# Summing a fifth of the edge messages of a graph network with plain float32 matmuls

## The chip, the cores and the metric

The kernel runs on one core of one Trainium2 chip. The metric is the device time of one execution in microseconds. Engines are TensorE (matmuls; its weight loads are listed apart), VectorE, ScalarE, GpSimd and SyncE (which only starts transfers here).

## The reference, cut to what matters

Two graph networks run one after the other on 3125 nodes with 64 values each and 100,000 edges sorted by target. The change lies in the second one, in its power iterations:

```python
for l in range(2):                                   # layers
    h = layernorm(x); scores -> w (one weight per edge and head, a softmax over the edges of a source)
    A = 0.85 * w
    Z = broadcast(h)                                 # (nodes, 2 heads, 64)
    for _ in range(3):                               # power iterations
        msg = A[:, :, None] * Z[dst]                 # a row for every edge
        Z = segment_sum(msg, src) + 0.15 * h         # summed over the edges of a source
    x = Z.reshape(nodes, 128) @ W_o + x
```

Everything is float32 in the reference.

## The kernel before, in words

Nodes are cut into 25 tiles of 128. Edges are sorted into blocks by the tile of their source and the tile of their target, and each block is padded to two chunks of 128 edges, so a tile of sources has SC = 50 chunks. Gathering and summing over edges are matmuls with one-hot matrices, which an earlier part of the kernel writes to memory as 8-bit floats.

`spread_sums` (line 2026 on) does one power iteration: for each tile of sources and each chunk it gathers the rows of Z of the chunk's targets, multiplies them by the edge weights, and sums them into the chunk's sources. It is called six times, three times in each of two layers, with a short VectorE phase between calls (`mix`, lines 901 to 911). In the first call of a layer (`first`) both heads share the 64 columns of h, so 64 columns are gathered, and two columns of weight sums are added to the 128 of the messages: GW = 130. In the other two calls 128 columns are gathered and GW = 128.

A call handles chunks in units of SU = 10, so NS = 5 units for a tile. A unit goes through these steps, each on one engine:

- SyncE loads the one-hot matrices of a tile, 800 KB of targets and 800 KB of sources, two tiles ahead at most.
- `gather` (TensorE, line 2070): 30 matmuls, 3 for each chunk, since the table Z is held as three bfloat16 parts. They add up in PSUM (`gps`, two buffers), which holds the rows in full precision.
- `weigh` (VectorE, line 2099, and a small copy at line 2096 in the first call): the gathered rows times the weights, into `gw`, which has a place for each of the five units.
- `highest` (ScalarE, line 2130): copies `gw` into `halves` as reduced-precision float32 (`float32r`), the high part.
- `lowest` (VectorE, line 2104): `gw` minus the high part, the low part, next to it in `halves` (two buffers).
- `widen` (ScalarE, line 2123): the one-hot matrix of the sources, from 8-bit floats to float32r, into `wide` (two buffers).
- `total` (TensorE, line 2081): 10 matmuls, one for each chunk, with `wide` as the weights and both parts beside each other as the moving columns: 256 (260) columns, which add up in `aps` over all five units of the tile.
- `keep` (VectorE, lines 2111 and 2113, once for a tile): adds the sums of the high and of the low part into `acc`.

The order on each engine is written out by `skewed`, which gives each step a lead in units. In step k TensorE does `gather` of unit k+3 and then `total` of unit k; VectorE does `weigh` of unit k+1, `lowest` of unit k and, where unit k-1 ended a tile, `keep` for it; ScalarE does `highest` of unit k and `widen` of unit k. Units are counted on across tiles. The waits are on counters: `gather` of unit u waits for `weigh` of unit u-2 (its PSUM buffer), `highest` and `widen` of unit u for `total` of unit u-2 (their buffers), `lowest` for `highest`, `total` for `lowest` and `widen`, `keep` for the tile's last `total`.

Plain float32 matmuls, with neither operand marked as float32r, stand elsewhere in the kernel: in the scores (line 217, 256 columns) and in the dense layers (lines 2438, 2439 and 2441, 64 columns). Line 616 sums with float32r operands over 32 to 96 columns.

Of the kernel before, what the change touches and what calls it, by code (L numbers as in the profile page):

```python
# [4 lines left out]
F32 = mybir.dt.float32  # L5
# [43 lines left out]
def after(eng, sem, t, per, off, apart=False):  # L49

    if isinstance(t, int):
        if t * per + off > 0:
            eng.wait_ge(sem, t * per + off)
    elif apart:
        wait_value(eng, sem, t * per + off)
    else:
        eng.wait_ge(sem, t * per + off)
# [74 lines left out]
def gnn_program(nc, x_in, src_in, dst_in, attr_in, type_in, W1, b1, W2, b2, rel, ln_g, ln_b,  # L132
# [27 lines left out]
    with top:  # L160
# [1631 lines left out]
        def fast_path():  # L1792
# [233 lines left out]
            def spread_sums(name, first, table, weights, acc):  # L2026

                F, GW = (D, 2 * D + 2) if first else (2 * D, 2 * D)
                SU = 10
                NS = SC // SU  # L2030
                with ExitStack() as ctx:
                    ot = sb(name + "_ot", [T, 2, 2, SC * T], F8, ctx)
                    gw = sb(name + "_gw", [T, NS, SU, GW], F32, ctx)
                    halves = sb(name + "_halves", [T, 2, SU, 2, GW], FR, ctx)
                    wide = sb(name + "_wide", [T, 2, SU, T], FR, ctx)
                    gps = ctx.enter_context(nc.psum_tensor(name + "_gps", [T, 2, 12, 2 * D], F32))
                    aps = ctx.enter_context(nc.psum_tensor(name + "_aps", [T, 2, 512], F32))
                    sem = lambda n: take_sem(ctx, f"{name}_{n}")
                    targets_in = [sem(f"targets_in{i}") for i in range(2)]
                    sources_in = [sem(f"sources_in{i}") for i in range(2)]  # L2040
                    gathered, weighted, high, low, widened, summed, first_half, added = map(
                        sem, ["gathered", "weighted", "high", "low", "widened", "summed", "first_half", "added"])
                    block = ctx.enter_context(nc.Block())

                    def unit(eng, sem, t, n, i, off=1):
                        after(eng, sem, t, 2 * NS, NS * n + i + off, eng is not nc.vector)

                    @block.sync
                    def _(sp):
                        def body(t, tiles):  # L2050
                            for n in tiles:
                                g = bass.ds(t * 2 + n, 1)
                                after(sp, gathered, t, 2 * NS, NS * (n - 1), True)
                                sp.dma_start(ot[:, n, 0, :].bitcast(U8),
                                             onehots8[ODT, g, :, :].rearrange("a p w -> (a p) w")).then_inc(targets_in[n], 16)
                                after(sp, widened, t, 2 * NS, NS * (n - 1), True)
                                sp.dma_start(ot[:, n, 1, :].bitcast(U8),
                                             onehots8[OS, g, :, :].rearrange("a p w -> (a p) w")).then_inc(sources_in[n], 16)
                        tile_pairs(sp, body)

                    @block.tensor
                    def _(pe):
                        def gather(t, n, i):
                            if i == 0:
                                after(pe, targets_in[n], t, 16, 16, True)
                            unit(pe, weighted, t, n, i, -1)
                            for j in range(SU):
                                c = SU * i + j
                                for part in range(3):
                                    last = nc.tensor.matmul(gps[:, (NS * n + i) % 2, j, 0:F], ot[:, n, 0, c * T:(c + 1) * T],  # L2070
                                                            table[:, c // BCH, part, :], start=(part == 0), stop=(part == 2),
                                                            skip_group_check=True)
                            last.then_inc(gathered, 1)

                        def total(t, n, i):
                            unit(pe, widened, t, n, i)
                            unit(pe, low, t, n, i)
                            if i == 0:
                                after(pe, added, t, 2, n - 1, True)
                            for j in range(SU):  # L2080
                                last = nc.tensor.matmul(aps[:, n, 0:2 * GW], wide[:, (NS * n + i) % 2, j, :],  # L2081
                                                        halves[:, (NS * n + i) % 2, j, :, :].rearrange("p k w -> p (k w)"),
                                                        start=(i == j == 0), stop=(i == NS - 1 and j == SU - 1), skip_group_check=True)
                            last.then_inc(summed, 1)
                        skewed(pe, NS, [(3, gather), (0, total)])

                    @block.vector
                    def _(dve):
                        def weigh(t, n, i):
                            b = (NS * n + i) % 2  # L2090
                            unit(dve, gathered, t, n, i)
                            unit(dve, low, t, n, i, 1 - NS)
                            g, o = gps[:, b, 0:SU, 0:F], gw[:, i, :, :]
                            w = weights[:, bass.ds(t * 2 + n, 1), SU * i:SU * i + SU, :].rearrange("p a c h -> p (a c) h")
                            if first:
                                nc.vector.tensor_scalar(o[:, :, 2 * D:2 * D + 2], w, 1.0, None, ALU.mult)
                            heads = o[:, :, 0:2 * D].rearrange("p c (h d) -> p c h d", h=H)
                            g = g.unsqueeze(2).to_broadcast([T, SU, H, D]) if first else g.rearrange("p c (h d) -> p c h d", h=H)
                            nc.vector.tensor_tensor(heads, g, w.unsqueeze(3).to_broadcast([T, SU, H, D]), ALU.mult).then_inc(weighted, 1)  # L2099

                        def lowest(t, n, i):
                            b = (NS * n + i) % 2
                            unit(dve, high, t, n, i)
                            nc.vector.tensor_tensor(halves[:, b, :, 1, :], gw[:, i, :, :], halves[:, b, :, 0, :].bitcast(F32),  # L2104
                                                    ALU.subtract).then_inc(low, 1)

                        def keep(t, n, i):
                            if i == NS - 1:
                                unit(dve, summed, t, n, i)
                                a = acc[:, bass.ds(t * 2 + n, 1), 0:GW].rearrange("p a w -> p (a w)")  # L2110
                                nc.vector.tensor_scalar(a, aps[:, n, 0:GW], 1.0, None, ALU.mult).then_inc(first_half, 1)
                                after(dve, first_half, t, 2, n + 1)
                                nc.vector.tensor_tensor(a, a, aps[:, n, GW:2 * GW], ALU.add).then_inc(added, 1)
                        skewed(dve, NS, [(1, weigh), (0, lowest), (-1, keep)])

                    @block.scalar
                    def _(act):
                        def widen(t, n, i):
                            b = (NS * n + i) % 2
                            if i == 0:  # L2120
                                after(act, sources_in[n], t, 16, 16, True)
                            unit(act, summed, t, n, i, -1)
                            nc.scalar.activation(wide[:, b, :, :].rearrange("p c e -> p (c e)"), ot[:, n, 1, SU * i * T:SU * (i + 1) * T],  # L2123
                                                 ACT.Copy).then_inc(widened, 1)

                        def highest(t, n, i):
                            b = (NS * n + i) % 2
                            unit(act, weighted, t, n, i)
                            unit(act, summed, t, n, i, -1)
                            nc.scalar.activation(halves[:, b, :, 0, :], gw[:, i, :, :], ACT.Copy).then_inc(high, 1)  # L2130
                        skewed(act, NS, [(0, highest), (0, widen)])
# [374 lines left out]
```

## Time and profile before

| what | us |
|---|---|
| median of 3 runs | 5301.42 (5301.09 to 5317.44) |
| the profiled execution | 5298.21 |
| its span, from the first to the last instruction | 5296.5 |
| TensorE busy | 3467.4 |
| VectorE busy | 4506.1 |
| ScalarE busy | 3303.1 |
| `gather`, 22,500 matmuls | 1193.4 |
| `total`, 7,500 matmuls | 1074.2 |
| `weigh`, 750 instructions | 1112.8 |
| `lowest`, 750 instructions | 1115.5 |
| `highest` / `widen`, 750 each | 957.9 / 943.1 |

Busy times of an engine are sums over its instructions. A matmul's duration includes the time until its last column has come out, while the next one already streams, so the pace of matmuls is read from starts, not from durations. A row of the timeline merges instructions of one kind that follow one another: its start, the time from there to the end of the last, and their number.

### The profile page before, as it was taken

The page shows a single profiled execution, that of the slowest core. Times are in us where ns is not written, and L with a number is a line of the kernel's source. Part 1 is how long each engine was busy: PE and PEld are TensorE (multiplying, and loading weights), DVE is VectorE, ACT ScalarE, POOL GpSimd, SP SyncE. Part 2 cuts the span into 40 slices and gives each one's busy share as a digit, 9 for nine tenths or more (in the row PEclk, how much of TensorE's full clock was granted, in tenths as well). Part 3 has the DMA queues.
Part 4 walks back from the last instruction along what each step waited for, and adds up shares of the span by engine and source line. Part 5 has one row for each costly group of instructions (what it writes and reads, how often), then busy time and mean ns, then how long its engine had stood idle before and what let it go on. Part 6 is the DMA issues. An engine that isn't in the chain of part 4 may idle for free. (4 is left out here: it accounts for less than half of the span.)

```text
span 5296.5 us, 133785 instructions
## 1 busy us (share of the span) xinstructions
PE 3467.4 (65%) x51164; PEld 3121.4 (59%) x51179; DVE 4506.1 (85%) x5378; ACT 3303.1 (62%) x4520; POOL 160.0 (3%) x113
## 2 busy tenths in 40 slices
PE   1667587777942222688799799432225887997995
PEld 0566576664522221577799799212224776997994
DVE  4999688982148999999999999469999998998995
ACT  1999417772015656688688688245656885886883
POOL 0333200000000000000000000000000000000000
PEclk9666658888755555899899899555557998998996
DMA  1111265556403333332233233023332332332330
GB/s 34 57 54 59 98 265 217 228 231 222 155 0 119 124 117 105 106 106 98 94 112 104 94 111 105 0 97 114 122 119 94 106 111 81 112 111 84 114 113 25
DMA packets 118932, 585.26 MB, mean 111 GB/s; under 512 B 21746, under 2 KB 22770, under 8 KB 115564
## 3 DMA queue, kind: packets, MB, share of 16 engines
q1 hardware_dynamic: 104364, 501.02, 27.3%
q10 hardware_dynamic: 14400, 81.93, 3.8%
q8 instruction: 115, 1.88, 0.1%
q14 instruction: 53, 0.43, 0.0%
HBM read 479.37 MB, written 103.53 MB: 110 GB/s over the span
## 5 line engine op out<-in xcount | busy, mean ns | idle before, releaser
L2070 PE MATMUL f_l_spread_gps<-f__parts,f_l_spread_ot 128*128 128x128 bf16 (+1 forms) x22500 | 1193.4, 211 | 172.6 <-DMA f_l_spread_ot<-onehots 138.6
L2130 ACT ACTIVATE f_l_spread_halves<-f_l_spread_gw 128x1280 fp32r<-128x1280 f32 (+1 forms) x750 | 957.9, 1277 | 552.0 <-PE f_l_spread_aps L2081 331.5
L2070 PEld LDWEIGHTS f_l_spread_gps<-f__parts,f_l_spread_ot 128*128 128x128 fp8e4 x22500 | 1086.2, 98 | 238.2 <-DMA f_l_spread_ot<-onehots 139.6
L2081 PE MATMUL f_l_spread_aps<-f_l_spread_halves,f_l_spread_wide 128*128 128x256 f32 (+1 forms) x7500 | 1074.2, 289 | 117.1 <-DVE f_l_spread_halves L2104 116.2
L2099 DVE TENSOR_TENSOR f_l_spread_gw<-f_l_spread_gps,f__w_edge 128x1280 f32<-128x1280 f32 x750 | 1112.8, 1484 | 41.8 <-PE f_l_spread_gps L2070 41.3
L2104 DVE TENSOR_TENSOR f_l_spread_halves<-f_l_spread_gw,f_l_spread_halves 128x1280 fp32r<-128x1280 f32 (+1 forms) x750 | 1115.5, 1487 | 2.8 <-ACT f_l_spread_halves L2130 2.7
L2081 PEld LDWEIGHTS f_l_spread_aps<-f_l_spread_halves,f_l_spread_wide 128*128 128x128 f32 x7500 | 940.7, 189 | 142.8 <-issue 132.5
L2123 ACT ACTIVATE f_l_spread_wide<-f_l_spread_ot 128x1280 fp32r<-128x1280 fp8e4 x750 | 943.1, 1257 | 0.0
L2343 ACT ACTIVATE f_l_prod_a<-f_l_ot,f_l_shifted 128x128 bf16<-128x128 fp8e4 x2000 | 588.8, 386 | 381.1 <-DVE f_l_shifted L2253 381.1
L2004 ACT ACTIVATE f_out<-f_psT 128x1024 fp8e4<-128x1024 f32 (+1 forms) x350 | 306.7, 942 | 248.9 <-PE f_psT L1978 160.7
L1950 DVE TENSOR_TENSOR f_out<-iotab,f_lows 128x1024 fp8e4<-128x1024 bf16 (+1 forms) x350 | 365.4, 1102 | 6.2 <-DVE f_lows L1944 4.7
L2275 DVE TENSOR_TENSOR f_l_prod_d<-f_l_ot,f_l_shifted 128x1024 bf16<-128x1024 fp8e4 (+1 forms) x300 | 338.5, 1128 | 0.0
L1978 PE MATMUL f_psT<-ident,f_out 128*128 128x128 fp8e4 x2500 | 217.3, 242 | 134.6 <-ACT f_out L2004 124.6
L642 ACT ACTIVATE arranged<-sent 128x3600 bf16<-128x3600 bf16 x25 | 228.8, 9155 | 90.9 <-DVE sent L497 90.9
L1978 PEld LDWEIGHTS f_psT<-ident,f_out 128*128 128x128 fp8e4 x2500 | 172.6, 109 | 162.0 <-issue 142.5
L2198 PE MATMUL f_l_pick<-f__pick_dst,f_l_ot 128*128 128x6 bf16 x2500 | 73.8, 167 | 243.3 <-DVE f_l_val L2241 221.0
L593 PEld LDWEIGHTS psFields<-arranged,slot 128*128 128x128 bf16 x2400 | 155.9, 167 | 125.0 <-issue 117.5
L593 PE MATMUL psFields<-arranged,slot 128*128 128x75 bf16 x2400 | 159.9, 255 | 105.7 <-DVE slot L542 105.7
L2207 PE MATMUL f_l_pick<-f_l_stab,f_l_ot 128*128 128x6 bf16 x2500 | 73.9, 167 | 231.2 <-DMA f_l_ot<-onehots 165.0
L2198 PEld LDWEIGHTS f_l_pick<-f__pick_dst,f_l_ot 128*128 128x128 fp8e4 x2500 | 70.8, 104 | 247.6 <-issue 223.6
L2207 PEld LDWEIGHTS f_l_pick<-f_l_stab,f_l_ot 128*128 128x128 fp8e4 x2500 | 70.9, 104 | 234.2 <-issue 214.6
L2221 PE MATMUL f_l_upick<-f_l_mtab,f_l_ot 128*128 128x6 bf16 x2500 | 73.8, 167 | 176.3 <-DVE f_l_mtab L2304 176.3
(261 smaller groups left out, 4148.8 us busy)
## 6 DMA issues: line engine op xcount, KB each, us to landing
f_l_spread_ot<-onehots SPq DMA_DIRECT2D x300, 800.0 KB, 4.4
f_l_ot<-onehots SPq DMA_DIRECT2D x150, 800.0 KB, 5.8
onehots<-f_out ACTq DMA_DIRECT2D x100, 800.0 KB
f_ids<-f_id_dram SPq DMA_DIRECT2D x25, 1600.0 KB, 7.2
f_near_count<-edge_counts SPq DMA_DIRECT2D x50, 800.0 KB, 4.4
attr<-in_edge_attr SPq DMA_DIRECT2D x24, 1024.0 KB, 5.4
edge_counts<-f_count SPq DMA_DIRECT2D x25, 800.0 KB, 5.6
x<-in_x SPq DMA_DIRECT2D x1, 768.0 KB
```

Of the source, the lines that this page charges most:

```text
L593: last = nc.tensor.matmul(psF[:, t % 2, h * 3 * NT:(h + 1) * 3 * NT], slot[:, n, h * T:(h + 1) * T, c], arranged[:, t % 3, col, :], start= ...
L1950: last = nc.vector.tensor_tensor(out8[:, n, 2 + k, 8 * i * T:(8 * i + m) * T].rearrange("p (c e) -> p c e", e=T), iotab[:, :].unsqueeze(1) ...
L1978: last = nc.tensor.matmul(psT[:, k, c * T:(c + 1) * T], out8[:, n, 2 + k, o:o + T], ident8[:, :], start=True, stop=True, skip_group_check= ...
L2004: nc.scalar.activation(out8[:, n, k, 8 * i * T:(8 * i + m) * T], psT[:, k, 0:m * T], ACT.Copy, saturate=False).then_inc(copied, 1)
L2070: last = nc.tensor.matmul(gps[:, (NS * n + i) % 2, j, 0:F], ot[:, n, 0, c * T:(c + 1) * T], table[:, c // BCH, part, :], start=(part == 0) ...
L2081: last = nc.tensor.matmul(aps[:, n, 0:2 * GW], wide[:, (NS * n + i) % 2, j, :], halves[:, (NS * n + i) % 2, j, :, :].rearrange("p k w -> p ...
L2099: nc.vector.tensor_tensor(heads, g, w.unsqueeze(3).to_broadcast([T, SU, H, D]), ALU.mult).then_inc(weighted, 1)
L2104: nc.vector.tensor_tensor(halves[:, b, :, 1, :], gw[:, i, :, :], halves[:, b, :, 0, :].bitcast(F32), ALU.subtract).then_inc(low, 1)
L2123: nc.scalar.activation(wide[:, b, :, :].rearrange("p c e -> p (c e)"), ot[:, n, 1, SU * i * T:SU * (i + 1) * T], ACT.Copy).then_inc(widene ...
L2130: nc.scalar.activation(halves[:, b, :, 0, :], gw[:, i, :, :], ACT.Copy).then_inc(high, 1)
L2275: nc.vector.tensor_tensor(prod_d[:, D_MADE.index(k) % 2, 0:size_of(k), :, :], *factors(n, k), ALU.mult).then_inc(made_d, 1)
L2343: last = nc.scalar.activation(prod_a[:, a, j, h, :], ot[:, n, 1, c * T:(c + 1) * T], ACT.Copy, scale=shifted[:, n, c, h:h + 1])
```

## The change

With SPLIT = 4, units 0 to 3 of each tile are handled as before. Unit 4 has no `highest` and no `lowest`: its `total` multiplies the one-hot weights, read as plain float32, with `gw` itself, read as plain float32, over GW columns, and adds into the columns in which the high parts are summed. `total` of unit 4 waits for `weigh` instead of `lowest`, and `weigh` of unit 4 waits for the `total` of the tile before instead of its `lowest`, since that is now what last reads `gw`. The counters of the low parts count four units a tile (`halved`). The last matmul over both parts no longer ends the accumulation; the last plain one does.

```diff
+                SPLIT = NS - 1
...
+                    def halved(eng, sem, t, n, i, off=1):
+                        after(eng, sem, t, 2 * SPLIT, SPLIT * n + i + off, eng is not nc.vector)
...
                         def total(t, n, i):
                             unit(pe, widened, t, n, i)
-                            unit(pe, low, t, n, i)
+                            if i < SPLIT:
+                                halved(pe, low, t, n, i)
+                            else:
+                                unit(pe, weighted, t, n, i)
                             if i == 0:
                                 after(pe, added, t, 2, n - 1, True)
                             for j in range(SU):
-                                last = nc.tensor.matmul(aps[:, n, 0:2 * GW], wide[:, (NS * n + i) % 2, j, :],
-                                                        halves[:, (NS * n + i) % 2, j, :, :].rearrange("p k w -> p (k w)"),
-                                                        start=(i == j == 0), stop=(i == NS - 1 and j == SU - 1), skip_group_check=True)
+                                w = wide[:, (NS * n + i) % 2, j, :]
+                                if i < SPLIT:
+                                    last = nc.tensor.matmul(aps[:, n, 0:2 * GW], w,
+                                                            halves[:, (NS * n + i) % 2, j, :, :].rearrange("p k w -> p (k w)"),
+                                                            start=(i == j == 0), stop=False, skip_group_check=True)
+                                else:
+                                    last = nc.tensor.matmul(aps[:, n, 0:GW], w.bitcast(F32), gw[:, i, j, :], start=False,
+                                                            stop=(j == SU - 1), skip_group_check=True)
...
                         def weigh(t, n, i):
                             b = (NS * n + i) % 2
                             unit(dve, gathered, t, n, i)
-                            unit(dve, low, t, n, i, 1 - NS)
+                            if i < SPLIT:
+                                halved(dve, low, t, n, i, 1 - SPLIT)
+                            else:
+                                unit(dve, summed, t, n, i, 1 - NS)
...
                         def lowest(t, n, i):
+                            if i >= SPLIT:
+                                return
                             b = (NS * n + i) % 2
-                            unit(dve, high, t, n, i)
+                            halved(dve, high, t, n, i)
...
                         def highest(t, n, i):
+                            if i >= SPLIT:
+                                return
```

## Rows read from the trace of the kernel before

**Rows 1.** The page: busy time of each engine, and tenths in 40 slices.

```profile
PE 3467.4 (65%) x51164; PEld 3121.4 (59%) x51179; DVE 4506.1 (85%) x5378; ACT 3303.1 (62%) x4520; POOL 160.0 (3%) x113
...
DVE  4999688982148999999999999469999998998995
...
PEclk9666658888755555899899899555557998998996
```

**Rows 2.** Windows: busy us of each engine, granted clock; a 64-column and a 128-column iteration.

```profile
2146.00:2520.00 374.00, 305.51 (x4970) 272.53 (x4970) 371.23 (x419) 301.78 (x247) 0.00 (x0) 1.00 0.32 107
2555.00:2921.00 366.00, 364.66 (x4977) 359.12 (x4978) 360.78 (x296) 300.78 (x248) 0.00 (x0) 0.99 0.32 109
```

**Rows 3.** Waits: 2200 to 2500 us (first), 2600 to 2900 us (second).

```profile
PE f_l_spread_aps L2081 <- DVE f_l_spread_halves L2104: 41.5, 100, 0.6
...
ACT f_l_spread_halves L2130 <- PE f_l_spread_aps L2081: 50.6, 103, 0.5
```

**Rows 4.** Timeline (start, us, engine, line), a 128-column iteration.

```profile
3239.46 1.49 DVE L2099 TENSOR_TENSOR f_l_spread_gw<-f_l_spread_gps,f__w_edge 128x1280 f32<-128x1280 f32 x1
...
3240.87 1.48 DVE L2104 TENSOR_TENSOR f_l_spread_halves<-f_l_spread_gw,f_l_spread_halves 128x1280 fp32r<-128x1280 f32 x1
...
3241.47 1.85 PE L2070 MATMUL f_l_spread_gps<-f__parts,f_l_spread_ot 128*128 128x128 bf16 x30
...
3243.12 1.43 PE L2081 MATMUL f_l_spread_aps<-f_l_spread_halves,f_l_spread_wide 128*128 128x256 f32 x10
...
3244.39 1.85 PE L2070 MATMUL f_l_spread_gps<-f__parts,f_l_spread_ot 128*128 128x128 bf16 x30
...
3253.51 0.29 DVE L2111 TENSOR_SCALAR f__acc<-f_l_spread_aps 128x128 f32 x1
...
3254.13 1.49 DVE L2099 TENSOR_TENSOR f_l_spread_gw<-f_l_spread_gps,f__w_edge 128x1280 f32<-128x1280 f32 x1
```

**Rows 5.** The timeline of a 64-column iteration; the last row is its form's mean.

```profile
2299.91 1.48 DVE L2099 TENSOR_TENSOR f_l_spread_gw<-f_l_spread_gps,f__w_edge 128x1280 f32<-128x1280 f32 x1
...
2301.31 1.50 DVE L2104 TENSOR_TENSOR f_l_spread_halves<-f_l_spread_gw,f_l_spread_halves 128x1300 fp32r<-128x1300 f32 x1
...
2304.83 1.50 DVE L2104 TENSOR_TENSOR f_l_spread_halves<-f_l_spread_gw,f_l_spread_halves 128x1300 fp32r<-128x1300 f32 x1
...
2305.06 1.03 PE L2070 MATMUL f_l_spread_gps<-f__parts,f_l_spread_ot 128*128 128x64 bf16 x30 [0.47 <-DVE f_l_spread_gw L2099]
...
2306.33 1.49 DVE L2099 TENSOR_TENSOR f_l_spread_gw<-f_l_spread_gps,f__w_edge 128x1280 f32<-128x1280 f32 x1
...
2306.48 1.44 PE L2081 MATMUL f_l_spread_aps<-f_l_spread_halves,f_l_spread_wide 128*128 128x260 f32 x10 [0.39 <-DVE f_l_spread_halves L2104]
...
2315.03 1.48 DVE L2099 TENSOR_TENSOR f_l_spread_gw<-f_l_spread_gps,f__w_edge 128x1280 f32<-128x1280 f32 x1
...
L2070 PE MATMUL f_l_spread_gps<-f__parts,f_l_spread_ot 128*128 128x64 bf16 x7500 | 261.4, 193 | 61.5 <-DMA f_l_spread_ot<-onehots 27.5 <-DVE f_l_spread_gw L2099 25.6
```

**Rows 6.** Float32 matmuls elsewhere: ns min/median/max of a line; stretches of the timeline.

```profile
L2439 PE MATMUL f_layer_ps<-w_sums,f_sums_T x100: 275/421/473, 1318.0 to 1487.1; 128*128 128x64 f32 x100
...
1318.31 0.39 PE L2441 MATMUL f_layer_ps<-w_sums,attr_T 128*128 128x64 f32 x2
...
L616 PE MATMUL psNodes<-attr_nodes,attr_halves x880: 259/275/429, 151.7 to 595.1; 128*128 128x96 f32 x135, 128*128 128x64 f32 x21, 128*128 128x32 f32 x20
...
534.79 3.31 PE L616 MATMUL psNodes<-attr_nodes,attr_halves 128*128 128x32 f32 x28
...
L217 PE MATMUL rel_psW<-wr,rel_tT x8: 627/627/787, 14.1 to 21.7; 64*125 64x256 f32 x8
...
20.23 2.07 PE L217 MATMUL rel_psW<-wr,rel_tT 64*125 64x256 f32 x4
...
1525.28 1.22 PE L217 MATMUL f_l_score_psW<-wht,f_l_score_tT 64*128 64x256 f32 x2
```

**Rows 7.** Windows as in rows 2, over plain float32 matmuls.

```profile
1322.00:1325.50 3.50, 3.50 (x15) 3.03 (x14) 0.00 (x0) 0.00 (x0) 0.00 (x0) 0.50 0.00 0
...
1525.00:1530.00 5.00, 3.08 (x6) 1.18 (x6) 0.95 (x3) 1.01 (x4) 0.00 (x0) 0.50 0.00 0
...
1318.00:1319.90 1.90, 1.90 (x13) 1.63 (x12) 0.00 (x0) 0.00 (x0) 0.00 (x0) 0.98 0.00 0
```

## The prediction, made before the changed kernel ran

> **What bounds the kernel now.** I read the page first: VectorE is busy for 85% of the span and TensorE for 65%, and in the second half both stand at 9 tenths with TensorE's granted clock at 8 to 9 tenths [rows 1]. The changed code runs in six stretches of that half, one per power iteration. The windows view gives them [rows 2]: an iteration that gathers 64 columns (the first of each layer) takes about 374 us, with VectorE busy for 371 of them and TensorE for 306; one that gathers 128 columns takes about 366 us, with TensorE busy for 365, VectorE for 361, ScalarE for 301. There are two of the first kind and four of the second, some 2210 us in all, at a clock of 0.99 to 1.00.
>
> Next the waits, since two engines look full at once. In 300 us of a 64-column iteration TensorE waits 41.5 us for VectorE's low parts, so VectorE sets the pace; in 300 us of a 128-column iteration nobody but ScalarE waits [rows 3]. The timeline shows why [rows 4]. TensorE: ten summing matmuls from 3243.12 to 3244.39 (1.27 us), thirty gathering ones from 3241.47 to 3243.12 (1.65 us), so 2.92 us per unit and 14.64 per tile of five units. VectorE: from one multiply at 3239.46 to that of five units later at 3254.13, 14.67 us, made of ten passes at 1.40 us and two short copies of 0.62 us together. So here the two are equally long, and whichever gets longer work sets the new pace. In a 64-column iteration a tile takes 15.12 us (2299.91 to 2315.03), all VectorE [rows 5].
>
> **What the change takes away.** In unit 4 of each tile one subtraction on VectorE (1.40 us to the next start with 128 columns, 1.50 less the 0.08 that the small copy ahead of the next multiply takes, so 1.42, with 130) and one ScalarE copy (about 1.27 us). ScalarE has slack in both kinds [rows 2, 3], so its copy is worth nothing by itself. VectorE's tile falls to 13.27 us and 13.70 us.
>
> **What it adds.** Ten matmuls over 256 (260) columns, whose operands are marked as reduced-precision float32, become ten plain float32 ones over 128 (130) columns. The trace of before has plain float32 elsewhere: line 2439 issues 25 matmuls in each of two layers and shows 100 records, and as many weight loads [rows 6]. So a plain one is two pairs of a load and a matmul: twenty pairs in place of ten. The length of a pair:
> - Load: line 616 holds float32 weights and streams only 32 columns; 28 of them take 3.31 us, less a last one's 0.26, over 27 gaps: 113 ns [rows 6]. That is the load, for 32 columns at 2.4 GHz are 13 ns.
> - Stream: line 217 is plain over 256 columns. Two take 1.22 us, the last alone 0.63, so the first gap is 0.59; four take 2.07, so the two gaps after it are (2.07 - 0.63 - 0.59) / 2 = 0.425 us [rows 6]. That is 512 columns at 1.2 GHz, the level at which the 0.59 was taken [rows 7]. Each half streams its columns twice: 128 columns are 256/2.4 = 107 ns at the full clock.
> - Together: today's summing matmul has the same kind of load and the same 107 ns of stream (256 columns once), and ten take 1.27 us, which with some 0.09 for the first is 0.118 each. A plain pair over 64 columns at the full clock is 0.39 - 0.275 = 0.115 us [rows 6]. So load and stream lie over each other, and I take the row with the same stream, 0.1175 us; ends 0.112 and 0.22 (load and stream one after the other).
>
> The block grows by 10 x 0.1175 = 1.175 us, from 1.27 to about 2.45.
>
> [...]
>
> **128 columns.** TensorE's tile becomes 14.64 + 1.175 = 15.81 us against VectorE's 13.27, so TensorE alone is the bound. Does it stall? Its one new dependence is late news of unit 4: VectorE's two copies wait for the sum, behind them the next multiply waits, and for that TensorE's fourth gather. From the end of the plain block TensorE has a gather, a sum and so 2.92 us before it needs that multiply; VectorE needs 0.1 + 0.62 + 1.48 = 2.20. Covered; if not, it would cost at most the 2.2. The wait of the multiply on the previous tile's sums is older by three units, and ScalarE's widening has lost a copy ahead of it. Each iteration: 25 x 1.175 = 29.4 us. In its last tile some 0.8 us come back, since the last sum waits no longer for a subtraction (estimate). Four: 4 x 28.6 = +114 us.
>
> **64 columns.** TensorE's work per tile is 5 gathers of about 0.87 (thirty take 1.03, the last one alone 0.19, so 29 gaps of 0.029), 4 x 1.28 and 2.46, so 11.9 us, below VectorE's 13.70 [rows 5]. VectorE would gain 1.42 us a tile if it never waited. But it does, at the copies of the finished sum. Count from the start of the subtraction of unit 3: the multiply of the next tile's unit 0 starts at 1.50 and ends at 2.98, that of unit 1 starts at 2.98, the subtraction of unit 0 at 4.38, and VectorE is free for the copies at 5.80. TensorE starts the gather of unit 2 only when the multiply of unit 0 is done, at 3.1 (0.14 after it, as at 2305.06), the plain block behind it at 4.0, and it ends 1.44 + 1.175 = 2.6 later, at 6.6. The copies start at 6.7, 0.9 late. Today nothing waits there, for the block is half as long and sits behind an earlier subtraction. Net gain 1.42 - 0.9 = 0.5 us, with 0.55 taken since the 0.1 of wake-ups is rough: 25 x 0.55 x 2 = -27 us. Ends: 0 and 1.42, so 0 to -71 us.
>
> DMAs are the same in number and size; SyncE's waits are for gathers and widenings, both kept. Mixing steps between iterations are untouched.
>
> **Sum.** The profiled execution took 5298.2 us (span 5296.5, 1.7 around it). 5298.2 + 114 - 27 = 5385, slower by 1.6%. The median of the three runs, 5301.4, is 3 us above that execution, so I say 5386.
>
> **Rivals.**
> 1. VectorE keeps its saving. If the copies in a 64-column iteration find the sum ready, they give back 71 and not 27 us: 5342. For it: VectorE is the bound there, and TensorE has 68 us of idle time [rows 2]. Against: that idle time lies ahead of the block and can't be used, since the gather in front of it waits for VectorE. 10%.
> 2. [...] 6%.
> 3. The clock falls. In the dense layers, where TensorE does plain float32 over 64 columns and is busy all the time, it went from 1.00 to 0.50 and stayed there [rows 7]. If each plain block ran at 0.50, it would be 2.4 us longer in 150 tiles: 5386 + 360 = 5746, less if it falls now and then. Against: around the changed blocks stand 13 us a tile of the matmuls under which the clock stays at 0.99 to 1.00 today [rows 2]. 5%.
> 4. Faster. If a plain matmul over two full operands is one record and not two, the block stays at 1.27 us. Then 128-column iterations stay at TensorE's 14.64 us, and 64-column ones gain VectorE's 1.42 us: 5298 - 71 = 5227. It turns at the point where the block's growth costs 100 tiles what 50 gain, 0.5 us or 12 pairs. For it: transposes of float32 (not the same operation) show one record. Against: line 2439 and line 217 have two each. 4%.
>
> **How the numbers follow.** The forecast as worked out has 75%. Its own bounds: a pair of 0.112 us takes off some 14 us, and none of VectorE's saving in the 64-column iterations adds 27; edges between the two kinds of matmul of 0.1 us a tile are 10 to 15 us. The first rival lies at 5342. So 5340 to 5430, which leaves out the rivals 2 to 4 and a little of the tails. Slower by over 0.3% (16 us, about what can be told from no change here): the forecast and the rivals 1 to 3, 95%; within 0.3%: 1%, if the block costs just what is given back; faster: 4%.
>
> **What would show it.** Line of the summing matmul: 6000 records of 256 or 260 columns and 3000 (not 1500) of 128 or 130; a plain block of twenty in 2.6 us with its tail; gathers still at 1.65 us. The subtraction x600. 128-column iterations of 395 us with VectorE busy for some 330 and waiting for gathers; 64-column ones of about 360 us with a wait of 0.9 us at the accumulator copy, 25 times. Wrong if the pair isn't near 0.115 us, if the clock row shows dips inside iterations, or if the 64-column iterations don't get shorter.

## The result and the profile after

The changed kernel takes 5383.7 us (median of 4 runs, 5382.2 to 5385.2) against 5305.4 for the kernel before (4 runs, 5301.1 to 5317.4), a ratio of 1.0144 (95% interval 1.0125 to 1.0162). It was forecast at 5386 us. The profiled execution took 5385.2 us with a span of 5383.3, 86.8 more than the span before.

The page of the changed kernel: busy time of each engine, tenths in 40 slices, and the groups of the changed steps (the lines have moved: `gather` is line 2074, `total` 2090 over both parts and 2094 plain, `weigh` 2114, `lowest` 2121, `highest` 2149).

```profile
PE 3616.0 (67%) x52678; PEld 3285.9 (61%) x52679; DVE 4325.7 (80%) x5228; ACT 3123.6 (58%) x4370; POOL 160.0 (3%) x113
...
DVE  4999688981149999998888888379998997887885
...
L2121 DVE TENSOR_TENSOR f_l_spread_halves<-f_l_spread_gw,f_l_spread_halves 128x1280 fp32r<-128x1280 f32 (+1 forms) x600 | 895.3, 1492 | 90.7 <-ACT f_l_spread_halves L2149 88.4
L2090 PE MATMUL f_l_spread_aps<-f_l_spread_halves,f_l_spread_wide 128*128 128x256 f32 (+1 forms) x6000 | 862.2, 290 | 70.4 <-DVE f_l_spread_halves L2121 70.4
L2094 PE MATMUL f_l_spread_aps<-f_l_spread_gw,f_l_spread_wide 128*128 128x128 f32 (+1 forms) x3000 | 372.1, 280 | 0.0
```

These answer to [rows 1]. VectorE has lost 180 us of work (4506 to 4326), ScalarE 180, and the program is longer by 78. The 1500 matmuls of unit 4 have become 3000 records.

Windows of one iteration of each kind (columns as in [rows 2], which they answer to; the first of 64 columns, the second of 128):

```profile
2153.00:2524.00 371.00, 327.99 (x5250) 302.42 (x5250) 345.74 (x400) 275.31 (x225) 0.00 (x0) 0.99 0.31 108
2550.00:2949.00 399.00, 394.89 (x5250) 389.80 (x5250) 335.19 (x276) 274.97 (x225) 0.00 (x0) 0.99 0.29 100
```

In the 128-column iteration TensorE is busy for 395 of 399 us and VectorE for 335: before, both were full. In the 64-column one both have gaps. (The windows are not cut at the same places as those of [rows 2]; how much longer an iteration is follows below.)

The timeline of a 128-column iteration, for [rows 4]: the plain blocks of two tiles, what follows the second one, and VectorE beside it.

```profile
2696.61 2.45 PE L2094 MATMUL f_l_spread_aps<-f_l_spread_gw,f_l_spread_wide 128*128 128x128 f32 x20
...
2710.61 1.85 PE L2074 MATMUL f_l_spread_gps<-f__parts,f_l_spread_ot 128*128 128x128 bf16 x30
...
2712.29 2.45 PE L2094 MATMUL f_l_spread_aps<-f_l_spread_gw,f_l_spread_wide 128*128 128x128 f32 x20
...
2714.58 1.84 PE L2074 MATMUL f_l_spread_gps<-f__parts,f_l_spread_ot 128*128 128x128 bf16 x30
...
2714.92 0.29 DVE L2128 TENSOR_SCALAR f__acc<-f_l_spread_aps 128x128 f32 x1 [1.26 <-PE f_l_spread_aps L2094]
```

A tile takes 15.68 us from block to block, 1.05 more than before (14.63 us as a mean of the iteration's tiles). The block is 2.29 us to the next gather, where the ten matmuls of before took 1.27. VectorE waits 1.26 us for it, and TensorE goes on with the next gather without a gap. VectorE's waits in 2600 to 2900 us (columns as in [rows 3]: us in total, times, longest) are these two, and none for a gather:

```profile
DVE f__acc L2128 <- PE f_l_spread_aps L2094: 23.7, 19, 1.3
DVE f_l_spread_halves L2121 <- ACT f_l_spread_halves L2149: 17.7, 19, 1.0
```

The timeline of a 64-column iteration, for [rows 5]: VectorE's steps and TensorE's around one plain block, and the copy one tile later.

```profile
2297.24 1.51 DVE L2121 TENSOR_TENSOR f_l_spread_halves<-f_l_spread_gw,f_l_spread_halves 128x1300 fp32r<-128x1300 f32 x1
...
2300.22 1.49 DVE L2114 TENSOR_TENSOR f_l_spread_gw<-f_l_spread_gps,f__w_edge 128x1280 f32<-128x1280 f32 x1
...
2300.38 1.03 PE L2074 MATMUL f_l_spread_gps<-f__parts,f_l_spread_ot 128*128 128x64 bf16 x30
...
2301.25 2.48 PE L2094 MATMUL f_l_spread_aps<-f_l_spread_gw,f_l_spread_wide 128*128 128x130 f32 x20
...
2301.76 1.51 DVE L2121 TENSOR_TENSOR f_l_spread_halves<-f_l_spread_gw,f_l_spread_halves 128x1300 fp32r<-128x1300 f32 x1
...
2303.91 0.29 DVE L2128 TENSOR_SCALAR f__acc<-f_l_spread_aps 128x130 f32 x1 [0.63 <-PE f_l_spread_aps L2094]
...
2318.45 0.29 DVE L2128 TENSOR_SCALAR f__acc<-f_l_spread_aps 128x130 f32 x1 [0.61 <-PE f_l_spread_aps L2094]
```

The tile is 14.54 us here (2303.91 to 2318.45; 14.55 as a mean of the stretch), 0.56 less than before. VectorE is idle for 0.63 us ahead of the copy, until the plain block is done, as the prediction said it would be. From start to start the copy comes 2.15 us after the subtraction (2301.76 to 2303.91), where 1.42 is the step without a wait, so it is 0.73 us late. The subtraction itself waited a little for ScalarE's high part: it starts 1.54 us after the multiply and not 1.40. And 1.42 - 0.73 - 0.14 is 0.55, the gain of the tile.

From the first gather to the last copy the four 128-column iterations are 25.1 to 26.2 us longer each (103 us in all) and the two 64-column ones 11.4 and 12.2 us shorter (23.6 in all). That is 79 us, against 78 between the medians. The span differs by 8 more, nearly all of it ahead of the first iteration (2146.0 us before, 2153.2 after), in code that is the same; over the runs below that start lies between 2148.6 and 2159.2.

### The profile page after: what moved, and what is told of

The parts are those of the page before. It is cut to its first block and busy times, and to the rows that moved or that the text cites. A ratio compares the mean times of both kernels' runs of the same rounds, so it can differ in the third digit from the quotient of the medians.

```text
span 5383.3 us, 137141 instructions
## 1 busy us (share of the span) xinstructions
PE 3616.0 (67%) x52678; PEld 3285.9 (61%) x52679; DVE 4325.7 (80%) x5228; ACT 3123.6 (58%) x4370; POOL 160.0 (3%) x113
## 5 line engine op out<-in xcount | busy, mean ns | idle before, releaser
L2074 PEld LDWEIGHTS f_l_spread_gps<-f__parts,f_l_spread_ot 128*128 128x128 fp8e4 x22500 | 1097.5, 98 | 213.6 <-DMA f_l_spread_ot<-onehots 139.5
L2149 ACT ACTIVATE f_l_spread_halves<-f_l_spread_gw 128x1280 fp32r<-128x1280 f32 (+1 forms) x600 | 766.3, 1277 | 736.3 <-PE f_l_spread_aps L2090 361.2
L2121 DVE TENSOR_TENSOR f_l_spread_halves<-f_l_spread_gw,f_l_spread_halves 128x1280 fp32r<-128x1280 f32 (+1 forms) x600 | 895.3, 1492 | 90.7 <-ACT f_l_spread_halves L2149 88.4
L2090 PE MATMUL f_l_spread_aps<-f_l_spread_halves,f_l_spread_wide 128*128 128x256 f32 (+1 forms) x6000 | 862.2, 290 | 70.4 <-DVE f_l_spread_halves L2121 70.4
L2090 PEld LDWEIGHTS f_l_spread_aps<-f_l_spread_halves,f_l_spread_wide 128*128 128x128 f32 x6000 | 755.2, 190 | 87.0 <-issue 75.6
L2094 PE MATMUL f_l_spread_aps<-f_l_spread_gw,f_l_spread_wide 128*128 128x128 f32 (+1 forms) x3000 | 372.1, 280 | 0.0
L2094 PEld LDWEIGHTS f_l_spread_aps<-f_l_spread_gw,f_l_spread_wide 128*128 128x128 f32 x3000 | 350.7, 193 | 0.0
```

Source lines behind the costliest of these rows:

```text
L2090: last = nc.tensor.matmul(aps[:, n, 0:2 * GW], w, halves[:, (NS * n + i) % 2, j, :, :].rearrange("p k w -> p (k w)"), start=(i == j == 0), ...
L2094: last = nc.tensor.matmul(aps[:, n, 0:GW], w.bitcast(F32), gw[:, i, j, :], start=False, stop=(j == SU - 1), skip_group_check=True)
```

## The experiments

The theory: each iteration goes at the pace of its busiest engine. With 128 columns this is TensorE, which pays the longer block in full; with 64 it is VectorE, which is relieved and gives part of that back by waiting for the late block. The rivals are in each expectation. Each group of kernels has the kernel before measured beside it (5311.7 us for the first four, 5306.4 for the others). In the diffs, lines are against the changed kernel unless said otherwise; only the lines that matter are shown.

**The two kinds of iteration apart.**

```diff
-                SPLIT = NS - 1
+                SPLIT = NS - 1 if first else NS        # first kernel: 64 columns alone
+                SPLIT = NS if first else NS - 1        # second kernel: 128 columns alone
```

(The matmul that ends the accumulation of a tile moves along with it: `stop` is set at the last one of the last unit, in both forms.)

> The change in the 64-column iterations alone (two of six). Theory (VectorE sets the pace there, and gives back part of its saving at the copies of the sum): a tile falls from 15.11 to 14.55 us, so each of the two iterations from about 374 to 360 us, and the time is 28 us below before, ratio 0.995. Rival (the whole change costs TensorE time wherever it stands): slower than before by a third of the 80 us, some 27 us. The 128-column iterations stay at 14.63 us per tile under both.

Measured: 5276.5 us against 5311.7, ratio 0.9932 (0.9915 to 0.9949), so 35 us faster, with an interval of 27 to 45. A tile is 14.55 us in its 64-column iterations. The expected 28 us lie just inside the interval. The rival, slower by 27, is out.

> The change in the 128-column iterations alone (four of six). Theory (TensorE sets the pace there, so a block of 2.29 us in place of 1.27 is paid in full): 15.68 us per tile instead of 14.63, 100 tiles, so 105 us above before, ratio 1.020, and with the kernel of the first run the two parts add up to the change. Rival (the loss comes from something that both kinds share, such as the clock or the gaps between iterations): clearly less than 105 us.

Measured: 5409.6 us, ratio 1.0185 (1.0168 to 1.0202), so 98 us slower (89 to 107), with 105 expected. A tile is 15.68 us (blocks at 2709.53 and 2725.20, 15.67). The two parts add up to 98 - 35 = 63 us against 78 measured for the whole, within the intervals; in the traces the tiles of each kind are those of the change to 0.01 us. So the change is a gain and a loss in different iterations, and the loss is the larger by four times against two and 1.05 us against 0.56.

**The relief without the price.**

```diff
-                                    last = nc.tensor.matmul(aps[:, n, 0:GW], w.bitcast(F32), gw[:, i, j, :], start=False,
+                                    last = nc.tensor.matmul(aps[:, n, 0:GW], w, halves[:, (NS * n + i) % 2, j, 0, :], start=False,
...
                         def highest(t, n, i):
-                            if i >= SPLIT:
-                                return
```

and the waits that go with it. The low part of unit 4 is left out of the sums.

> Unit 4 of each tile is summed by its reduced-precision high part alone over 128 or 130 columns; its low part is left out. So VectorE is relieved as in the change, one subtraction a tile, and TensorE does ten pairs of a load and a matmul there and not twenty. Theory: in the 128-column iterations the relief is worth nothing, TensorE stays at about 14.6 us a tile (14.55 if a pair with a short stream is 0.112 and not 0.118 us); in the 64-column ones VectorE gives back the whole 1.42 us a tile, 13.70 us, since the sum is no longer late: 71 us, up to 80 with the first, ratio 0.985. Rival (VectorE and TensorE are both full in the 128-column iterations, so relief of either helps): 14.1 us or less a tile there, over 120 us in all.

Measured: 5238.1 us, ratio 0.9858 (0.9842 to 0.9875), 74 us faster by the medians (66 to 84 by the interval). Timeline of a 128-column iteration of this kernel, TensorE:

```profile
2705.32 1.31 PE L2094 MATMUL f_l_spread_aps<-f_l_spread_halves,f_l_spread_wide 128*128 128x128 f32 x10
2706.47 1.85 PE L2074 MATMUL f_l_spread_gps<-f__parts,f_l_spread_ot 128*128 128x128 bf16 x30
...
2719.84 1.31 PE L2094 MATMUL f_l_spread_aps<-f_l_spread_halves,f_l_spread_wide 128*128 128x128 f32 x10
```

The tile is 14.52 us, 0.11 less than before, and the block is 1.15 us, 0.12 less: TensorE's shorter block is all of the gain, and of VectorE's 1.4 us of relief no more than these 0.11 can have counted, since TensorE needs its 14.5 us whatever VectorE does. That doesn't show that VectorE set no pace before: its own ten passes at 1.40 us and two copies are 14.62 us a tile, it waits for nobody there [rows 3], and it is busy for 299.15 us in a window of 300 of the kernel before (columns as in [rows 2]):

```profile
2600.00:2900.00 300.00, 300.00 (x4105) 295.50 (x4104) 299.15 (x248) 249.37 (x206) 0.00 (x0) 1.00 0.34 112
```

So both engines were at their limit, and what a relief of TensorE alone would have been worth, no run here shows. In the 64-column iterations the tile falls to 13.85 us (13.93 in the second layer), and 13.70 was expected. Of the rest 0.12 us is a late subtraction again: the one behind two multiplies in a row starts 1.52 us after the second (2314.01 to 2315.53) and not 1.40.

**What the length of a plain pair depends on.** Both kernels touch the 128-column iterations alone. The first is the kernel with the 128-column part alone, its plain matmuls over half the columns (the other half of unit 4's sums is left out); the other is the kernel before with unit 4 plain over both parts, and its lines are against before.

```diff
-                                    last = nc.tensor.matmul(aps[:, n, 0:GW], w.bitcast(F32), gw[:, i, j, :], start=False,
+                                    last = nc.tensor.matmul(aps[:, n, 0:D], w.bitcast(F32), gw[:, i, j, 0:D], start=False,
```

> As the second run (128-column iterations alone), but the plain matmuls of unit 4 stream only 64 of the 128 columns; the other half of unit 4's sums is left out. Theory A (the weight load of a float32 pair, 0.112 us, sets its pace): twenty pairs still take 2.29 us and the tile 15.68 us. Theory B (the pair is the 107 ns of stream and a few ns more): twenty pairs of some 0.06 us, a block of 1.3 us, and the tile back near 14.7 us.

```diff
+                                w = wide[:, (NS * n + i) % 2, j, :]
+                                h = halves[:, (NS * n + i) % 2, j, :, :].rearrange("p k w -> p (k w)")
+                                if i == NS - 1 and not first:
+                                    w, h = w.bitcast(F32), h.bitcast(F32)
+                                last = nc.tensor.matmul(aps[:, n, 0:2 * GW], w, h,
```

> The kernel before, but in the 128-column iterations the ten matmuls of unit 4 run as plain float32 over all 256 columns of high and low parts; VectorE and ScalarE work as before. Theory (each half streams its columns twice, the load lies beside the stream): a pair is 512 columns at 2.4 GHz, 0.213 to 0.22 us, so twenty take 4.3 to 4.4 us in place of 1.27 and a tile 17.7 us, 300 us above before. Rival (load and stream lie one after the other): a pair of 0.32 us, 6.4 us, a tile of 19.8 us, 510 us above before. If a half streams once: 2.3 us, 15.7 us, 105 us above. If the granted clock falls under this much plain float32, the clock of the iterations shows it.

Measured: 5399.1 us and 5627.5 us, one run of each, so the argument rests on their timelines. TensorE's timeline with 64 columns:

```profile
2705.71 2.40 PE L2094 MATMUL f_l_spread_aps<-f_l_spread_gw,f_l_spread_wide 128*128 128x64 f32 x20
2707.94 1.84 PE L2074 MATMUL f_l_spread_gps<-f__parts,f_l_spread_ot 128*128 128x128 bf16 x30
...
2721.34 2.40 PE L2094 MATMUL f_l_spread_aps<-f_l_spread_gw,f_l_spread_wide 128*128 128x64 f32 x20
```

and with 256 columns, with a window of its iteration:

```profile
2712.72 4.54 PE L2085 MATMUL f_l_spread_aps<-f_l_spread_halves,f_l_spread_wide 128*128 128x256 f32 x20
2717.09 1.84 PE L2070 MATMUL f_l_spread_gps<-f__parts,f_l_spread_ot 128*128 128x128 bf16 x30
...
2730.48 4.54 PE L2085 MATMUL f_l_spread_aps<-f_l_spread_halves,f_l_spread_wide 128*128 128x256 f32 x20
...
2600.00:2950.00 350.00, 350.00 (x4132) 334.44 (x4130) 287.82 (x237) 239.20 (x198) 0.00 (x0) 1.00 0.28 93
```

Blocks of twenty pairs to the next gather: 2.23 us with 64 columns, 2.29 with 128, 4.37 with 256. Half the columns save 0.06 us of 2.29, and that lies in the first gap of a block (0.165 us with 128 columns, 0.112 with 64): behind it the pairs follow at 0.112 us, start to start, with 64 columns and with 128. So up to 128 columns it isn't the stream that sets the pace, and the load of the float32 weights, the same in all three, is what remains (by elimination: no run changes the load alone). It isn't the mere issue of a pair, for the gather's thirty pairs, whose weights are 8-bit floats, take 1.65 us over the same 128 columns, 0.055 each.

With 256 columns a pair is 0.219 us with the first gap in it and 0.216 behind it. What a stream alone takes, line 2409 of the kernel before shows, whose matmuls are bfloat16 over 512 columns. The first row below ran at a granted clock of 0.50 (one record of it lasts 0.634 us), the second at 1.00 (0.379):

```profile
1238.02 2.34 PE L2409 MATMUL f_near_psA<-f_near_count,f_parts 128*128 128x512 bf16 x5 [6.82 <-DVE f_rest L2388]
1238.00:1240.00 2.00, 1.98 (x5) 0.76 (x5) 0.00 (x0) 0.00 (x0) 0.00 (x0) 0.50 0.79 330
...
1384.99 1.46 PE L2409 MATMUL f_near_psA<-f_near_count,f_parts 128*128 128x512 bf16 x6
1384.90:1386.10 1.20, 1.20 (x9) 0.59 (x7) 0.00 (x0) 0.59 (x1) 0.00 (x0) 1.00 0.83 229
```

Start to start that is (2.34 - 0.63) / 4 = 0.427 us and (1.46 - 0.38) / 5 = 0.216 us. The gather's matmuls over 128 columns are 0.056 us apart behind their first gap, so 384 columns more take 0.160 us, 0.417 ns a column: these are the 2.4 GHz of the prediction and the expectations, and the 0.427 us at a clock of 0.50 their 1.2. So the pair over 256 plain columns takes just the time of 512 bfloat16 columns, with the full clock (0.216) as with the half one (0.425 on line 217 [rows 6], whose first gap of 0.59 us is the one it has at 0.50 [rows 7]), and nothing beside it: the load is hidden, and each half takes the time of its columns streamed twice (or once at half the rate, which times can't tell apart). The granted clock is 1.00 from 2600 to 2950 us, with a quarter of the tile in plain float32, so the clock doesn't fall under it in the middle of an iteration. The 321 us that this kernel lies above before (5306.4) are 100 tiles x (17.76 - 14.63) = 313 and a rest of 8 that a single run can't settle.

**Where the 64-column iterations lose their saving.** Three kernels with the change in the 64-column iterations alone.

```diff
-                        skewed(dve, NS, [(1, weigh), (0, lowest), (-1, keep)])
+                        skewed(dve, NS, [(1, weigh), (0, lowest), (-2 if first else -1, keep)])
```

> The first run (64-column iterations alone) with VectorE's two copies of the finished sum moved one unit later, behind the next multiply and subtraction. Theory (the wait of 0.63 us at the copies is the only place where the saving is lost): 13.9 us a tile, 60 us below before. Rival (ScalarE's high part of unit 1 waits for the same plain block, as its buffer rule counts every unit, so VectorE's next subtraction is late by as much): the wait moves from the copies to the subtraction of unit 1, the tile stays between 14.3 and 14.6 us and the time within 10 us of the first run's.

```diff
                             unit(act, weighted, t, n, i)
-                            unit(act, summed, t, n, i, -1)
+                            unit(act, summed, t, n, i, min(-1, SPLIT - NS - i) if i < 2 else -1)
```

on top of it:

> As the kernel with later copies, and ScalarE's high part of units 0 and 1 waits only for the last sum that read the halves buffer, not for the plain block. Theory (the late plain block reaches VectorE by these two ways and no others): VectorE never waits, 13.70 us a tile, 71 us below before, ratio 0.987. Rival (TensorE's own order, the gather of unit 3 behind the plain block, is late too): some 14.2 us a tile, 45 us below.

Measured: 5271.7 us against 5306.4, ratio 0.9937 (0.992 to 0.9953), with the first; 5241.9 us, ratio 0.9873 (0.9857 to 0.989), with both. The timeline of the first:

```profile
2302.56 1.29 ACT L2149 ACTIVATE f_l_spread_halves<-f_l_spread_gw 128x1300 fp32r<-128x1300 f32 x1 [0.94 <-PE f_l_spread_aps L2094]
...
2303.89 1.51 DVE L2121 TENSOR_TENSOR f_l_spread_halves<-f_l_spread_gw,f_l_spread_halves 128x1300 fp32r<-128x1300 f32 x1 [0.40 <-ACT f_l_spread_halves L2149]
...
2305.32 0.28 DVE L2128 TENSOR_SCALAR f__acc<-f_l_spread_aps 128x130 f32 x1
```

The copy no longer waits, but the subtraction does, 0.40 us, for a high part that ScalarE could only start when the plain block had ended. The tile is 14.32 us, just 0.23 less, and the ratio can't be told from the 0.9932 without the later copies. The rival was right: taking one wait away uncovers the next one behind the same block. The plain block doesn't read the buffer that ScalarE waits for, so that wait was only in the counting of units. With it gone, too, VectorE's tile is

```profile
2302.68 0.28 DVE L2128 TENSOR_SCALAR f__acc<-f_l_spread_aps 128x130 f32 x1
...
2316.50 0.29 DVE L2128 TENSOR_SCALAR f__acc<-f_l_spread_aps 128x130 f32 x1
```

13.82 us, and the gain 65 us by the medians (58 to 76 by the interval) with 71 expected. The 0.12 us above 13.70 are one more short wait: where two multiplies stand in a row, the subtraction behind them starts 1.53 us after the second and not 1.40, since ScalarE's high part is just being made.

One more plain unit (`SPLIT = NS - 2 if first else NS`):

> As the one before, with two plain units in five in the 64-column iterations. VectorE's tile would be 13.70 - 1.42 = 12.28 us; TensorE's work is 5 x 0.87 + 3 x 1.28 + 2 x 2.3 = 12.8 us. Theory (the longer of two sets the pace, with little slack to hide the two plain blocks in a row): 12.8 to 13.5 us a tile, 80 to 115 us below before, ratio 0.982. Rival (two plain blocks in a row starve VectorE of gathered rows, since a gather waits for the multiply two units back): over 13.7 us, no better than one plain unit.

Measured: 5217.4 us against 5306.4, ratio 0.9832 (0.9816 to 0.9848), 89 us faster and the fastest of all kernels here that leave nothing out. The window 2200 to 2500 us of this kernel, a 64-column iteration:

```profile
2200.00:2500.00 300.00, 287.61 (x4720) 278.43 (x4719) 278.41 (x332) 213.06 (x173) 0.00 (x0) 0.99 0.32 109
```

A tile is 13.33 us, as the theory had it, though VectorE's own work is 12.28: among its waits is one of 0.59 us a tile for ScalarE's high part. No engine is full in the window, which runs over the end of the iteration; there TensorE is busier than VectorE (288 to 278 us), where in the kernel before it was 306 to 371 in 374 [rows 2]. A third plain unit was not tried: it would add over 1 us a tile to TensorE, which works 12.8 of the 13.33 already.

## Why the prediction was right, and where it was off

- **The bound of each kind of iteration.** Right for both in the changed kernel. With 128 columns the two engines were equally long before, as the prediction said, and "whichever gets longer work sets the new pace": TensorE got it, and the kernel with the relief alone shows that VectorE's lighter load gives back no more than 0.11 us of its 1.4.
- **Twenty pairs for ten, and loads beside streams.** Right: 3000 records, and 0.216 us for a pair over 256 columns behind the first gap, which is the pace of 512 bfloat16 columns and leaves the load nothing beside the stream. One after the other, the 0.113 us of the load and this stream would be 0.33.
- **The length of a pair.** This is the term that was off in size. It was taken as 0.1175 us, by the row with as much stream; the block is 2.29 us, 0.1145 a pair with the first gap in it and 0.112 behind it. All twenty pairs are shorter than the ten of before (0.118), so the block grew by 1.02 us and not by ten pairs of 0.1175; a further 0.03 is at the edge, in the gather ahead of it (1.68 us and not 1.65). A tile is 15.68 us and not 15.81, and the four iterations cost 103 us and not 114. The lower end, 0.112, by the row of line 616 with the same load, was the right one. "The row with the same stream" was the wrong choice since, as the 64-column kernel shows, the stream isn't what the pair waits for. The upper end, 0.22 for load and stream one after the other, no run shows.
- **The 128-column iterations don't stall.** Right for TensorE: VectorE's wait of 1.26 us lies beside a gather and reaches nobody. But one sign missed. VectorE was to wait for gathers, and it waits for none: its free time goes to the copies, which wait for the plain block, and to a subtraction that waits for ScalarE's high part, which ScalarE could only start when TensorE had freed its buffer (in 2600 to 2900 us ScalarE waits 29.4 us for the plain block ahead of it, 19 times).
- **The late copies in the 64-column ones.** The mechanism was right, as its removal shows: with the copies and the buffer wait out of the way the tile falls from 14.55 to 13.82 us. Counted as the prediction counts, from the start of the subtraction of unit 3 (2297.24, in the timeline above), the gather starts at 3.14 us, the block at 4.01 and the copies at 6.67, against 3.1, 4.0 and 6.7; the block with its tail is 2.48 us and not 2.6. What the count missed is VectorE's own path: its last subtraction starts at 4.52 and not at 4.38, since it waits for ScalarE's high part. So VectorE is free at 5.94 and not at 5.80, and the wait is 0.73 us and not 0.9, but the tile is the same, because the copies start when the block is done. The gain of 0.56 us against 0.55 rests on the right wait, with two small errors in it that cancel: the block ends 0.1 us sooner than was said, and the copies follow 0.18 us behind it and not 0.1. The two iterations gave back 23.6 us, not 27, for the reason in the next point.
- **The ends of iterations.** With 128 columns 0.5 us came back at each (25.7 against 25 x 1.05), 0.8 was estimated. With 64 columns nothing was set down, and some 2 us of each iteration's 14 (25 x 0.56) were lost, in part to the clock, as told below.
- **The sum.** 5386 against 5383.7 is better than its terms: the loss was put 11 us too high and the gain 4 too high, so the net was 79 us and not 87, and the base of 5298 us was a low execution of a kernel whose median is now 5305. The two errors cancel.
- **The rivals.** VectorE doesn't keep its saving unless the copies and the buffer wait are moved; a load adds nothing to a stream of 0.216 us; a plain matmul is two records (3000 for 1500). The clock doesn't fall while gathers and sums alternate (1.00 from 2600 to 2900 us); it does in the last microseconds of some iterations (0.61 from 2513 to 2519 us), as in the kernel before (0.64 from 4408 to 4414 us). In the fourth rival a number was wrong: growth of 0.5 us is 4 more pairs of 0.1175, so it turns at some 14 pairs and not at 12. And 3 us of base on 5385 would be 5388, not 5386.

## What to carry to other kernels

Where two engines were equally full, taking work off one of them was worth next to nothing here: 1.4 us a tile off VectorE gave 0.1 at most where TensorE needs the same 14.6 us, and up to 1.3 where TensorE has room, so the same edit belongs in the one kind of iteration and not in the other. Moving work to an engine with idle time pays only as far as that time lies where the result is due (here 0.56 us a tile of 1.42): look for every step that waits for the last unit of a group, also through buffers that it doesn't use. A plain float32 matmul cost two loads and, over 256 columns, the time of four streams (0.216 us a pair); with 64 columns it was as dear as with 128 (0.112 us a pair).

## What was not expected of the hardware

TensorE's clock fell at the end of the 64-column iterations. TensorE's timeline there and the windows around it, in the changed kernel:

```profile
2514.06 2.28 PE L2090 MATMUL f_l_spread_aps<-f_l_spread_halves,f_l_spread_wide 128*128 128x260 f32 x10 [1.46 <-DVE f_l_spread_halves L2121]
...
2516.96 2.51 PE L2090 MATMUL f_l_spread_aps<-f_l_spread_halves,f_l_spread_wide 128*128 128x260 f32 x10 [0.62 <-DVE f_l_spread_halves L2121]
...
2519.26 3.32 PE L2094 MATMUL f_l_spread_aps<-f_l_spread_gw,f_l_spread_wide 128*128 128x130 f32 x20
...
2507.00:2513.00 6.00, 5.10 (x85) 4.58 (x83) 5.47 (x8) 4.81 (x5) 0.00 (x0) 1.00 0.00 0
2513.00:2519.00 6.00, 4.32 (x19) 4.08 (x20) 3.81 (x4) 3.70 (x3) 0.00 (x0) 0.61 0.01 4
2519.00:2523.00 4.00, 3.58 (x23) 3.39 (x21) 0.35 (x2) 0.00 (x0) 0.00 (x0) 0.73 0.00 0
```

With no gathers left, TensorE waits 1.46 us ahead of a block of sums, and the granted clock, 1.00 until then, is at 0.61 over the next stretch: ten matmuls take 2.28 and 2.51 us in place of 1.44, and the plain block 3.32 in place of 2.48. The second layer's end shows it too (4.00 us for the plain block).

It doesn't take the plain matmuls. The kernel before has the same waits at this place. In the first layer it kept the clock, as its blocks of 1.43 us show, but in the second it fell as well:

```profile
2520.88 1.44 PE L2081 MATMUL f_l_spread_aps<-f_l_spread_halves,f_l_spread_wide 128*128 128x260 f32 x10 [1.46 <-DVE f_l_spread_halves L2104]
...
2523.78 1.43 PE L2081 MATMUL f_l_spread_aps<-f_l_spread_halves,f_l_spread_wide 128*128 128x260 f32 x10 [1.46 <-DVE f_l_spread_halves L2104]
...
4405.29 2.35 PE L2081 MATMUL f_l_spread_aps<-f_l_spread_halves,f_l_spread_wide 128*128 128x260 f32 x10 [1.47 <-DVE f_l_spread_halves L2104]
4408.19 4.69 PE L2081 MATMUL f_l_spread_aps<-f_l_spread_halves,f_l_spread_wide 128*128 128x260 f32 x20 [0.55 <-DVE f_l_spread_halves L2104]
...
4402.00:4408.00 6.00, 3.78 (x20) 3.33 (x20) 6.00 (x7) 4.03 (x5) 0.00 (x0) 0.79 0.00 0
4408.00:4414.00 6.00, 4.65 (x20) 4.20 (x20) 2.14 (x4) 2.20 (x2) 0.00 (x0) 0.64 0.00 0
```

And in the kernel with the 128-column part alone, whose 64-column iterations hold no plain matmul, it fell at the end of the first one:

```profile
2526.73 2.32 PE L2090 MATMUL f_l_spread_aps<-f_l_spread_halves,f_l_spread_wide 128*128 128x260 f32 x10 [1.47 <-DVE f_l_spread_halves L2121]
...
2526.00:2532.00 6.00, 4.69 (x20) 4.28 (x20) 4.99 (x5) 4.25 (x4) 0.00 (x0) 0.58 0.00 0
```

In the changed kernel one 128-column iteration ended so too (0.76 from 3367 to 3374 us). The waits of 1.46 us between blocks, once the gathers are over, are what the 64-column ends share; why one of them keeps the clock and the next does not stays open. What it costs is an estimate. Without the fall the first layer's last sum in the changed kernel would have ended some 1.9 us sooner (the plain block starts 1.0 us late and takes 0.84 longer). The iteration gained 11.4 us where 25 tiles of 0.56 are 14, so that is most of the difference. In the second layer the kernel before paid for a fall too: its iteration is 383.0 us long and the first layer's 381.5.
